# First-layer node steps of a two-layer graph network: products of the next node behind the linear part, other order of norm and one-hots, earlier message load

**Profiler page.** How to read it: one execution, slowest core, us unless ns; L and a number is a source line. 1 busy time by engine, 2 the same in 40 slices (tenths; PEclk the granted TensorE clock), 3 DMA queues, 4 the chain that set the end, 5 groups by cost and what they waited for, 6 DMA issues and landing times.

```text
span 7550.4 us, 146088 instructions
## 1 busy us (share of the span) xinstructions
PE 5916.5 (78%) x52495; PEld 4839.7 (64%) x52495; DVE 5580.6 (74%) x7220; ACT 3778.9 (50%) x11678; POOL 5604.1 (74%) x4470
## 2 busy tenths in 40 slices
PE   2666666666666588888888888888858999999998
PEld 1544444454444467777777777777747887788887
DVE  3766666666666577777777777777737888888888
ACT  1322222232222355555555555555526777777776
POOL 0888888888888437777777777777777888887887
PEclk6777777777777799999999999999979999999999
DMA  5777777777775246766666766766642222222222
GB/s 171 231 228 226 225 225 227 227 227 226 225 228 183 91 163 227 234 220 226 231 223 222 234 224 222 232 227 218 219 147 85 93 93 97 94 92 92 92 93 75
DMA packets 693184, 1381.03 MB, mean 183 GB/s; under 512 B 106047, under 2 KB 500077, under 8 KB 666863
## 3 DMA queue, kind: packets, MB, share of 16 engines
q1 hardware_dynamic: 539727, 1090.23, 45.1%
q0 software_dynamic: 152736, 281.45, 11.0%
HBM read 587.20 MB, written 784.08 MB: 182 GB/s over the span
## 4 chain that ended last, share of the span: by engine, by line
PE 56%; DVE 18%; issue 15%; ACT 8%; DMA 1%; SPq 1%; POOL 0%; DVEq 0%; POOLq 0%; ACTq 0%
PE node_ps L1327 14%; DVE zs L1017 7%; PE prods_ps L1276 5%; PE prods_ps L1295 5%; PE s_ps L1186 4%; ACT onehot L1676 4%; PE prods_ps L1279 3%; PE prods_ps L1173 3%; PE m_ps L1204 3%; DVE q L1027 2%; PE node_ps L1343 2%; PE m_ps L1343 2%; PE turn_ps L1314 2%; PE node_ps L1204 2%; ACT q_t L1574 1%
## 5 line engine op out<-in xcount | busy, mean ns | idle before, releaser
L627 POOL DMA_INDIRECT slots<-pay,slot_all x3136 | 3363.4, 1073 | 865.7 <-issue 840.9
L1327 PEld LDWEIGHTS node_ps<-msgs,onehot 128*125 128x125 f32 x6800 | 1058.2, 209 | 380.0 <-ACT onehot L1682 281.1
L1327 PE MATMUL node_ps<-msgs,onehot 128*125 128x160 f32 x6800 | 1106.9, 328 | 221.7 <-ACT onehot L1682 221.7
L1186 PE MATMUL s_ps<-ident,picks_sb 128*125 128x128 f32 x1568 | 451.7, 440 | 861.9 <-issue 859.8
L1676 ACT ACTIVATE onehot<-node_iota,msgs 128x125 f32<-128x125 f32 x3400 | 1030.9, 402 | 109.2 <-POOLq L689 107.5
L1063 DVE TENSOR_REDUCE upd<-work 125x48 f32<-125x3072 f32 x300 | 1002.3, 3341 | 3.4
L1186 PEld LDWEIGHTS s_ps<-ident,picks_sb 128*125 128x125 f32 x1568 | 362.0, 320 | 907.5 <-issue 898.1
L1050 DVE TENSOR_TENSOR work<-prods_ps,yv 125x1024 f32<-125x1024 f32 x800 | 930.4, 1214 | 10.8 <-DVE upd L1063 0.5
L1462 ACT COPY picks_sb<-s_ps 125x512 f32<-125x512 f32 x392 | 229.7, 586 | 1322.8 <-PE s_ps L1186 1322.8
L717 POOL TENSOR_TENSOR q<-xt,yv 125x3072 f32<-125x3072 f32 x100 | 547.7, 5477 | 348.9 <-PE turn_ps L1314 331.5
L702 POOL TENSOR_TENSOR q<-xt,yv 125x512 f32<-125x512 f32 x400 | 430.8, 1079 | 474.9 <-PE turn_ps L1314 451.3
(11 more groups left out here) (285 smaller groups left out, 14581.4 us busy)
## 6 DMA issues: line engine op xcount, KB each, us to landing
msgs<-slots SPq DMA_DIRECT2D x200, 1428.0 KB, 6.3
slots<-zero SPq DMA_DIRECT2D x183, 1386.0 KB
win<-table SPq DMA_DIRECT2D x784, 160.0 KB, 2.5
picks<-picks_sb SPq DMA_DIRECT2D x196, 512.0 KB, 3.1
picks_sb<-picks SPq DMA_DIRECT2D x196, 512.0 KB
table<-tab SPq DMA_DIRECT2D x200, 350.0 KB
slots<-pay,slot_all POOLq DMA_INDIRECT x3136, 4.1
spill_in<-spill_sums SPq DMA_DIRECT2D x200, 80.0 KB, 6.0
```

The costliest lines, as they stand in the source:

```text
L627: g.indirect_dma_start(out=slots[layer][:, :], out_offset=bass.IndirectOffsetOnAxis(ap=slot_all[:, j:j + 1], axis=0), in_=pay[q][:, j - UB ...
L1186: mm = te.transpose(s_ps[0:WROWS, P * j:P * j + P], pick_e[hh][:, UB // 2 * part + j, :, :].rearrange("p n c -> p (n c)"), ident[:, :])
L1327: te.matmul(node_ps[0:HM, 0:D], onehot[:, j, :], msgs[b][:, j, 0:D], start=(j == 0), stop=False)
```

**Timings so far.**

| | value |
|---|---|
| median of 3 runs | 7541.95 us (7537.35 to 7567.72) |
| the profiled execution, own time | 7552.13 us |
| its span | 7550.4 us |
| mean granted TensorE clock | 0.89 |
| PE busy | 5916.5 us (78%) |
| DVE busy | 5580.6 us (74%) |
| ACT busy | 3778.9 us (50%) |
| POOL busy | 5604.1 us (74%) |
| DMA | 1381.03 MB, mean 183 GB/s |

**Reference program.**

```python
def layer(x, row, col, edge_attr, ...):
    xj0, xj1 = _split(x[col])                       # gather
    m0, m1 = _tp(xj0, xj1, e0, e1, wm...)           # message of each edge
    d0, d1 = _lin(xj0, xj1, lm0, lm1)
    agg = segment_sum(merge(m0 + d0, m1 + d1), row) # sum at the receiving node
    a0, a1 = _split(agg)
    # node update: bilinear in the node and its sum
    u0 = einsum('nu,nv,uvw->nw', x0, a0, wu000) + einsum('nuk,nvk,uvw->nw', x1, a1, wu110)
    u1 = einsum('nu,nvk,uvw->nwk', x0, a1, wu011) + einsum('nuk,nv,uvw->nwk', x1, a0, wu101)
    return x + merge(u0 + ud0, u1 + ud1)            # ud: linear part of x
x = layernorm(x + layer(x, ...)); x = layernorm(x + layer(x, ...))
```

**Change tried.** On TensorE the products 0 to 3 of tile t are now made in step t itself, behind the linear part of tile t-1 (before: at the start of step t+1), with the turn of tile t's rows (`turn_y`) ahead of the linear part and into the bank `s_ps` instead of `turn_ps`. On ScalarE the statistics of the norm (`deviation`) of tile t-1 come late in step t instead of tile t-2's early in it, and the one-hots' two halves (`distances`, `selections`) are placed elsewhere. On VectorE the last addition of the outer products comes behind the first mixed reduction. On the SyncE queue the messages of tile t+2 are loaded as soon as tile t's are summed; before, the same load was issued in step t+1, behind that step's loads of rows and windows.

```diff
--- before.py
+++ after.py
@@ -550,7 +550,7 @@
                 if layer == 0:
                     if within(c, -1, NCH - 1):
                         load_windows(1, later(chunk))
-                if within(t, 0, NT - 1):
+                if layer == 1 and within(t, 0, NT - 1):
                     if within(t, 1, NT):
                         sp.wait_ge(s["edges_done"], t)
                         if within(t, 1, NT - 1):
@@ -563,6 +563,10 @@
                     load_recs(1, later(later(chunk)))
                 if layer == 0 and within(c, -2, STRIPS[1] - 2):
                     fill(1, later(later(chunk)))
+                if layer == 0 and within(t, 0, NT - 2):
+                    sp.wait_ge(s["edges_done"], t + 1)
+                    load_msgs(layer, later(later(k)))
+                    load_spilled(layer, later(later(k)))
                 if layer == 0 and within(t, 2, NT + 2):
                     store_table(1, (t - 2, half - 1, b))
 
@@ -578,6 +582,8 @@
                 first_msgs(layer)
                 sp.wait_ge(s["sp_done"], 1)
                 load_spilled(layer, (0, 0, 0))
+                if layer == 0:
+                    load_spilled(layer, (1, 0, 1))
                 if layer == 0:
                     step_sweep(sp, lambda k, chunk: node_step(0, k, chunk))
                 else:
@@ -1072,8 +1078,8 @@
                         inverse(layer, t - 2)
                     q_add(1)
                     mixed_mul(R0)
+                    mixed_sum(R0)
                     q_add(2)
-                    mixed_sum(R0)
                     mixed_mul(R0 + 1)
                     mixed_sum(R0 + 1)
                 if nodes and layer == 1:
@@ -1256,8 +1262,8 @@
                 edges, nodes, rows = within(t, 0, NT), within(t, 1, NT + 1), layer == 0 and within(t, 2, NT + 2)
                 units = layer == 0 and within(c, 0, NCH)
 
-                def bilinear(r):
-                    if not nodes:
+                def bilinear(r, n=n, nb=nb):
+                    if not within(n, 0, NT):
                         return
                     if r == 0:
                         te.wait_ge(s["y_turned_out"], 3 * n + 3)
@@ -1348,9 +1354,11 @@
                     if not edges:
                         return
                     te.wait_ge(s["y_out"], Y_OUT * t + Y_OUT)
-                    if layer == 1 and nodes:
+                    if nodes:
                         te.wait_ge(s["y_turned_out"], 3 * t)
-                    to = (turn_ps, s_ps)[layer]
+                    if layer == 0 and within(c, 0, NCH):
+                        te.wait_ge(LS[1]["pay_out"], 8 * c + PAIRS)
+                    to = s_ps
                     te.transpose(to[:, 0:HM], xa[0:HM, 0, :, :].rearrange("p c u -> p (c u)"), idn)
                     te.transpose(to[:, 2 * HM:3 * HM], xa[0:HM, 1, :, :].rearrange("p c u -> p (c u)"), idn)
                     te.transpose(to[0:3 * V, HM:2 * HM], yx[b][0:HM, :], idn).then_inc(s["y_turned"], 1)
@@ -1366,36 +1374,36 @@
                     turn_y()
                     linear()
                     return
-                bilinear(0)
-                bilinear(1)
                 message(0, 0)
                 message(0, 1)
-                bilinear(2)
+                bilinear(4)
                 message(0, 2)
-                bilinear(3)
+                bilinear(5)
                 message(0, 3)
-                bilinear(4)
-                bilinear(5)
                 sum_edges()
                 scalar_sums()
                 turn_q(0)
                 message(1, 0)
                 turn_q(1)
+                turn_y()
                 linear()
-                turn_y()
+                bilinear(0, t, b)
+                if edges:
+                    te.wait_ge(s["y_turned_out"], 3 * t + 3)
                 message(1, 1)
+                bilinear(1, t, b)
                 if rows:
-                    if edges:
-                        te.wait_ge(s["y_turned_out"], 3 * t + 3)
                     if within(t, 3, NT + 2):
                         te.wait_ge(LS[1]["t_out"], t - 2)
                     if nodes:
                         te.wait_ge(s["q_turned_out"], 2 * n + 2)
                     table_turn(1, m, res[b], (s["normed"], t - 1))
                 message(1, 2)
+                bilinear(2, t, b)
                 if rows:
                     free = [(s["lin_out"], n + 1)] if nodes else []
                     table_rows(1, m, node_ps[0:HM, 0:2 * S + 3 * V], turn_ps[0:HM, 0:3 * (2 * V + S)], *free)
+                bilinear(3, t, b)
                 message(1, 3)
 
             for layer in range(2):
@@ -1595,7 +1603,7 @@
                     ac.wait_ge(s["y_turned"], t + 1)
                     if within(t, 2, NT):
                         ac.wait_ge(s["lin"], t - 1)
-                    frm = (turn_ps, s_ps)[layer]
+                    frm = s_ps
                     ac.copy(a2_t[b][:, :], frm[:, 2 * HM:3 * HM]).then_inc(s["y_turned_out"], 1)
                     ac.copy(x2_t[b][:, :], frm[:, 0:HM]).then_inc(s["y_turned_out"], 1)
                     ac.copy(v_t[b][:, :], frm[0:3 * V, HM:2 * HM]).then_inc(s["y_turned_out"], 1)
@@ -1631,17 +1639,13 @@
                 where(0)
                 paid(0, 0)
                 paid(0, 1)
-                if within(t, 2, NT + 2):
-                    deviation(layer, t - 2)
-                if edges:
-                    selections(0, 3 * t + 2, HOT[1], HOT[2])
-                paid(0, 2)
-                paid(0, 3)
-                normal()
                 if edges:
                     distances(0, k, HOT[2], HOT[3])
+                normal()
+                paid(0, 2)
                 if edges:
                     selections(0, 3 * t + 3, HOT[2], HOT[3]).then_inc(s["hot"], 1)
+                paid(0, 3)
                 where(1)
                 features()
                 summed()
@@ -1650,20 +1654,22 @@
                 if within(t, 0, NT - 1):
                     distances(0, later(k), HOT[0], HOT[1])
                 turned_q(1)
+                turned_y()
                 paid(1, 0)
+                if within(t, 0, NT - 1):
+                    distances(0, later(k), HOT[1], HOT[2])
                 linear_out()
-                turned_y()
+                paid(1, 1)
                 if within(t, 0, NT - 1):
-                    selections(0, 3 * t + 4, HOT[0], HOT[1])
-                paid(1, 1)
+                    selections(0, 3 * t + 5, HOT[0], HOT[2])
                 if rows:
                     table_turned(1, m)
+                if nodes:
+                    deviation(layer, n)
                 paid(1, 2)
                 if rows:
                     table_made(1, m, node_ps[0:HM, 0:2 * S + 3 * V], turn_ps[0:HM, 0:3 * (2 * V + S)])
                 paid(1, 3)
-                if within(t, 0, NT - 1):
-                    distances(0, later(k), HOT[1], HOT[2])
 
             def distances(layer, k, j0, j1):
 
@@ -1688,8 +1694,8 @@
             ac.wait_ge(placed, UNITS)
             ac.wait_ge(LS[0]["sp_done"], 1)
             distances(0, (0, 0, 0), HOT[0], HOT[1])
-            selections(0, 1, HOT[0], HOT[1])
             distances(0, (0, 0, 0), HOT[1], HOT[2])
+            selections(0, 2, HOT[0], HOT[2])
             step_sweep(ac, lambda k, chunk: node_step(0, k, chunk))
             ac.wait_ge(LS[1]["sp_done"], 1)
             one_hot((0, 0, 0))
```

**Outcome.** The edit saved 5.2% of the run time.

The changed kernel takes 7153.65 us (median of 8 runs, 7148.69 to 7160.55), the kernel before 7546.58 us beside it; the ratio is 0.9478, 95% interval [0.9468, 0.9488].

The account below looks back on a forecast made before the run. The prediction took GpSimd as the next bound: 26.8 us a step plus 0.4 us of leftover waits, 27.2 us; 2.7 us less times 98 steps, 260 us off 7541.95, gave 7290 us, range 7215 to 7420.

Parts of the forecast that it names:

- What binds a step is a chain, no engine: First-layer node steps before the change: 29.9 us each, with TensorE busy only 26.2 us and VectorE 22.8 us.
- the 98 steps with scatters: First-layer node steps carrying scatters, some 98, each forecast 2.7 us shorter, 260 us together.
- VectorE's and the one-hot waits nearly vanish: First-layer steps: VectorE's 4.9 us wait for first products and TensorE's 2.1 us for one-hots should nearly go.
- The early load: Messages loaded half a step earlier in first-layer node steps; listed as part of the change, without a size.
- GpSimd is the next bound, 26.8 us a step: After the change, GpSimd's scatters, their idle and outer products, 897.4 us at their earlier lengths, set the first-layer step.
- 0.4 us of leftover waits: Waits still left in each first-layer step, added to GpSimd's 26.8 us to give 27.2 us.
- The recorded sum: Forecast saving: 2.7 us a step times 98, put at 260 us of 7541.95, giving 7290 us.
- The strongest way to the other side: GpSimd's outer products wait for VectorE's addition behind a 3346 ns reduction: 7870 us; slower by over 0.5% had chance 0.06.
- it hides under the summing of edges: Claim that the moved addition's delay mostly falls while TensorE sums edges, so the 3.35 us a step is mostly not added.
- a possible gain by the clock: TensorE's 26.2 us a step, just under the bound, could fall a little if its 0.95 clock rises with less idling.

**Why the prediction was right on the direction and wrong on the size.**

**The main cause.** The first layer's step fell from 29.9 to 26.1 us (16 scatters a step; 536 of them in 1000 us before, 614 after), because its chain of waits through VectorE, TensorE and ScalarE has become shorter than GpSimd's own work, and GpSimd now sets the step: it stood 103 us of 1000 before its outer products before, and 3.5 us after. 98 steps x 3.8 us are 372 of the 393 us. Three parts of the change do it only together. With the products behind the linear part alone the kernel took 7775 us, 3.0% more than before; with products and new one-hot order but the late load 7896 us, 4.7% more; with products and early load but the old order 7771 us, 2.8% more; with order and load but no products 7440 us, 1.4% less; with all 7154 us, 5.2% less. With the products moved and either of the other two missing, another wait grows by more than is won. The fourth part, VectorE's last addition of the outer products behind the reduction, is worth about 100 us of the whole: with it alone put back the kernel took 7258 us.

**"What binds a step is a chain, no engine": right.** Before, no engine was busy all through a step, and steps without scatters took about as long as the ones with them. VectorE's first-layer additions (start us, us) of the kernel before, then of the kernel after, in early steps:

```profile
2650.80 0.32 DVE L1093 TENSOR_TENSOR h<-lin,upd 125x160 f32<-125x160 f32 x1 [2.01 <-ACT lin L1590]
2678.25 0.33 DVE L1093 TENSOR_TENSOR h<-lin,upd 125x160 f32<-125x160 f32 x1 [0.44 <-ACT lin L1590]
2707.53 0.33 DVE L1093 TENSOR_TENSOR h<-lin,upd 125x160 f32<-125x160 f32 x1 [2.11 <-ACT lin L1590]
```

```profile
2638.01 0.32 DVE L1099 TENSOR_TENSOR h<-lin,upd 125x160 f32<-125x160 f32 x1
2660.23 0.33 DVE L1099 TENSOR_TENSOR h<-lin,upd 125x160 f32<-125x160 f32 x1
2682.46 0.33 DVE L1099 TENSOR_TENSOR h<-lin,upd 125x160 f32<-125x160 f32 x1
```

27.5 and 29.3 us apart before, 22.2 us after. Over the first five such intervals (2592.3 to 2735.2 us before, 2591.8 to 2704.7 us after) 30 us were saved. These steps have no scatters; the forecast counted only the 98 steps with scatters, and put nothing on these.

**"VectorE's and the one-hot waits nearly vanish": right in the main, in the kernel as a whole.** VectorE's wait for the first products fell from 4.9 to 1.3 us a step, TensorE's for the one-hots from 2.1 us to nearly nothing; VectorE's for GpSimd's outer products grew from 0.2 to 1.7 us, which costs nothing while GpSimd sets the step. But the forecast gave the two waits to two parts as if they added up. With the products moved alone, the second grew to 3.9 us a step.

**The early load was named and given no price: an omission that did no harm to the sum.** In the profile before nothing waits for messages, and the load alone changes nothing (7554 us). That shows slack in the old order only. The transfer lands some 10 us after its issue, and the issue hung behind a wait for the end of the step; with the products moved and the one-hots formed sooner, ScalarE stood 4.25 us for it in the step looked at and TensorE 4.5 us a step behind ScalarE (7896 us).

**"GpSimd is the next bound, 26.8 us a step": the mechanism right, the size off; this is the step that failed.** GpSimd's work a step was carried over as if it were fixed, and it isn't. The sum took GpSimd's scatters, gaps and outer products at their length before, 26.8 us, and 0.4 us of leftover waits, 27.2 us together. Measured are 26.1 us, with 0.1 us of waits before the outer products. That is 1.1 us a step, about 110 us of the 136 by which the forecast missed; the 30 us of the early steps are the rest. (The recorded sum is also rounded down: 2.7 x 98 is 265 us, which gives 7277 us, and not 7290.) That GpSimd is the bound was shown by work added there: 1.66 us of useless additions a step cost 231 us in all. What fell is the mean scatter, from 1124 to 1069 ns, 0.9 us over 16; the outer products rose by 0.2 us and the gaps fell by 0.2. The move of VectorE's last addition, which the forecast took only as a risk, brings nearly all of it: with that addition alone put back the scatter is 1115 ns, the wait before the outer products 0.5 us a step, the step 27.1 us and the kernel 7258 us, inside the range and next to the forecast's 27.2 us a step.

**Why the scatters fell.** A scatter takes 0.96 us, and two or three in every step take 1.2 to 2.1. The long ones stand where VectorE runs an instruction of 125x1024 with both inputs in SBUF. Of the scatters that start from 3700 to 4700 us in the timelines, 98 of 535 are longer than 1.1 us before the change (2.9 a step), 77 of 613 after it (2.0 a step) and 107 of 589 with the addition put back (2.9 a step). Every one of them overlaps VectorE's addition `q<-q` or its outer product `q<-xt,yv` and ends 0.83 to 0.90 us after it. What they take beyond 0.97 us makes 2.5 us a step before, 1.6 after and 2.3 with the addition put back: the 0.9 us. GpSimd and VectorE, the kernel before:

```profile
4215.43 1.79 POOL L627 DMA_INDIRECT slots<-pay,slot_all  x1 [0.30 <-issue]
4217.52 0.96 POOL L627 DMA_INDIRECT slots<-pay,slot_all  x1 [0.30 <-issue]
4218.51 1.07 POOL L702 TENSOR_TENSOR q<-xt,yv 125x512 f32<-125x512 f32 x1
4219.75 2.04 POOL L627 DMA_INDIRECT slots<-pay,slot_all  x1 [0.17 <-issue]
```

```profile
4215.18 1.20 DVE L1035 TENSOR_TENSOR q<-q 125x1024 f32<-125x1024 f32 x1
4216.31 3.47 DVE L1050 TENSOR_TENSOR work<-prods_ps,yv 125x1024 f32<-125x1024 f32 x3
4219.70 1.21 DVE L1035 TENSOR_TENSOR q<-q 125x1024 f32<-125x1024 f32 x1
```

The two scatters end 0.84 and 0.88 us after VectorE's addition ends, so they seem to start their work only then; those under the multiplications that read PSUM keep 0.96 us. The kernel after:

```profile
4203.48 1.98 POOL L633 DMA_INDIRECT slots<-pay,slot_all  x1 [0.17 <-issue]
...
4215.35 1.33 POOL L708 TENSOR_TENSOR q<-xt,yv 125x512 f32<-125x512 f32 x1
...
4219.41 1.54 POOL L633 DMA_INDIRECT slots<-pay,slot_all  x1 [0.30 <-ACT pay L1485]
```

```profile
4203.35 1.23 DVE L1041 TENSOR_TENSOR q<-q 125x1024 f32<-125x1024 f32 x1 [1.72 <-POOL q L708]
...
4214.54 1.22 DVE L1033 TENSOR_TENSOR q<-xt,yv 125x1024 f32<-125x1024 f32 x1
...
4218.90 1.20 DVE L1041 TENSOR_TENSOR q<-q 125x1024 f32<-125x1024 f32 x1
```

At 4203 us the same addition makes a scatter of 1.98 us, but at 4215 VectorE's outer product meets one of GpSimd's instead (1.33 us for 1.07), as in all 38 steps of that stretch, and the third meeting costs 0.58 us. So what the three meetings of a step cost depends on which instructions meet and when, which the order sets: 2.8 us in the step looked at before (scatters of 1.81, 1.79 and 2.04 us for 0.96), 1.9 us in the one after. The Trainium skill, page "SBUF — State Buffer", section "Who interferes with whom", says that a VectorE instruction with two SBUF inputs contends with a GpSimd instruction that reads SBUF; the trace agrees, with GpSimd's outer product at 1.33 instead of 1.07 us. The same section says that a `tensor_tensor` did not stall a DMA in a probe, with the inferred reason that it takes only the read interface of the shared ports and that descriptor generation needs the write interface. Here scatters issued during one take 1.79 to 2.04 us for 0.96. They read their offsets (`slot_all`) from SBUF, so the section's first rule may cover them; no run here parts the two. Putting the addition back brought the third long scatter of a step back. No run took all meetings away, so that they cause the long scatters is read from the timelines, without an exception in them, and not isolated.

**The strongest way to the other side, the addition behind the reduction stretching GpSimd's cycle to 7870 us: it didn't happen, and the move helps.** With the addition put back ahead of the reduction the kernel took 7258 us, 104 us more. The reason given, that it hides under the summing of edges, leaves out the gain. With the addition behind the reduction VectorE does 3.3 us of work in the time in which it would wait for GpSimd's last outer product; GpSimd has four more scatters to make before it needs the turn. At the same time the step of GpSimd was 27.1 us with the addition ahead and 26.1 behind, with a scatter of 1115 ns against 1069.

**TensorE.** The forecast had it just below the bound, with a possible gain by the clock; that came true. Its idle time fell from 12% to 4%, the granted clock rose from 0.95 to 1.00, and its busy time from 26.2 to 24.9 us a step (477.98 of 500 us at 26.1). So it did not become the bound.

**What to carry to other kernels.**

Where a chain through several in-order queues binds, list the waits in the order in which they'd bind after each removal: take one away and the next may grow by more than was won. Ask of every transfer that nothing waits for when it is issued and when its first reader will run in the new order, not whether it waits now. When an engine becomes the bound, its busy time per step isn't a constant if part of it comes from meeting another engine's instructions.

**What the runs showed of the hardware.**

An indirect DMA on GpSimd took 0.96 us, and up to 2.06 us when VectorE was in an addition or multiplication of two SBUF operands of 125x1024; it ended 0.83 to 0.90 us after that instruction. VectorE's own times change too: its outer product of 125x1024 took 2252 ns on the mean before and 1215 ns after, and its small sum of 125x160 took 325 ns in the kernel after and 1343 ns on the mean with the addition put ahead of the reduction, where the 27 of 37 that met an outer product of GpSimd took 1.72 us and the 10 others 0.33.

The load of 1428 KB of messages landed 9.7 us (median) after its issue in these steps, in the kernel with products and order moved and the load late, at a DMA share of 0.60; the profile page of the changed kernel gives 6.4 us over both layers, the second of which has a share of 0.26.
